# Dividing the attention by its row sums after the product instead of before the transpose

### What does this kernel compute?

```python
def _L0_conv_ref(x, t, wq, bq, wk, bk, wv, bv, wp, bp):
    q = jnp.einsum('bhwc,cd->bhwd', x, wq) + bq
    k = jnp.einsum('bhwc,cd->bhwd', x, wk) + bk
    v = jnp.einsum('bhwc,cd->bhwd', x, wv) + bv
    attn = jnp.einsum('bhwc,bHWc->bhwHW', q, k) * scale       # scale = 128 ** -0.5
    attn = jax.nn.softmax(attn.reshape(b, h, w, h * w), axis=-1).reshape(b, h, w, h, w)
    o = jnp.einsum('bhwHW,bHWc->bhwc', attn, v)
    return jnp.einsum('bhwc,cd->bhwd', o, wp) + bp + x

def _L1_conv_ref(x, gamma, beta, w_qkv, b_qkv, scale, w_out, b_out):
    h = group_norm(x.reshape(B, N, C), gamma, beta)            # 32 groups
    q, v, k = jnp.split(h @ w_qkv + b_qkv, 3, axis=-1)
    attn = jax.nn.softmax(scale * jnp.einsum('bnc,bmc->bnm', q, k), axis=-1)
    h = jnp.einsum('bnm,bmc->bnc', attn, v) @ w_out + b_out
    return h.reshape(B, H, W, C) + x
```

### What was edited?

For the first 60 tiles the exponentials go to the transpose undivided. When a group of four tiles is complete, VectorE takes the reciprocal of its 128 x 4 row sums at once. GpSimd's queue then writes them as one row of 512 to DRAM, and three slots later reads the row back into all 128 partitions. When the group's product is there, VectorE multiplies it by the spread reciprocals (`normed`, 128 x 512) and then adds bias and residual. In the first layer that is after the output weights. The last four tiles are normalised before the transpose, by VectorE instead of GpSimd.

```diff
+    LATE = len(groups) - 2
+    LATE_TILES = groups[LATE][0]
+    SPREAD_LAG = 3
+    closed_at = {m + tiles - 1: g for g, (m, tiles) in enumerate(groups[:LATE])}
+    spread_at = {n + SPREAD_LAG: g for n, g in closed_at.items()}
...
+        inv_rows = nc.dram_tensor("inv_rows", [LATE, COLS], F32).ap()
+        inv_all = [sb(f"inv_all{i}", [P, COLS]) for i in range(2)]
+        normed = [sb(f"normed{i}", [P, COLS]) for i in range(2)]
...
         def summed(g):
-            return freed(("z", g, 0)) if g < FIRST_GROUPS else (r_ready, g + 1 - FIRST_GROUPS)
+            return r_ready, g + 1
+
+        def scaled(g):
+            return freed(("z", g, 0)) if g < FIRST_GROUPS else (normed_ready, g + 1 - FIRST_GROUPS)
...
 # GpSimd, slot n
-                pool.wait_ge(inv_ready, n + 1)
-                pr = probs[n % PBUFS]
-                nc.gpsimd.tensor_scalar(pr[:], pr[:], inv_sum[:, n:n + 1], None, ALU.mult).then_inc(probs_ready, 1)
+                if n in spread_at:
+                    g = spread_at[n]
+                    if g >= 2:
+                        pool.wait_ge(*scaled(g - 2))
+                    pool.wait_ge(inv_stored, 16 * (g + 1))
+                    pool.dma_start(inv_all[g % 2][:], inv_rows[g, :].partition_broadcast(P)
+                                   ).then_inc(inv_spread[g % 2], 16)
...
+                if n in closed_at:
+                    g = closed_at[n]
+                    pool.wait_ge(inv_ready, g + 1)
+                    pool.dma_start(inv_rows[g, :].rearrange("(t p) -> p t", p=P),
+                                   inv_sum[:, n + 1 - PER:n + 1], allow_slow_non_contiguous=True
+                                   ).then_inc(inv_stored, 16)
...
 # VectorE, finish_group
+                if g < LATE:
+                    dve.wait_ge(inv_spread[g % 2], 16 * (g // 2 + 1))
+                    nc.vector.tensor_tensor(normed[g % 2][:], product, inv_all[g % 2][:], ALU.mult
+                                            ).then_inc(scaled(g)[0], 1)
+                    dve.wait_ge(*scaled(g))
+                    product = normed[g % 2][:]
                 nc.vector.scalar_tensor_tensor(r[b][:, cols], product, bias, r[b][:, cols], ALU.add, ALU.add
-                                               ).then_inc(summed(g)[0], 1)
+                                               ).then_inc(r_ready, 1)
...
 # VectorE, slot n
-                if n < SLOTS:
+                if n in closed_at:
+                    cols = slice(n + 1 - PER, n + 1)
+                    dve.wait_ge(exp_ready, n + 1)
+                    nc.vector.reciprocal(inv_sum[:, cols], row_sum[:, cols]).then_inc(inv_ready, 1)
+                if LATE_TILES <= n < SLOTS:
                     dve.wait_ge(exp_ready, n + 1)
                     nc.vector.reciprocal(inv_sum[:, n:n + 1], row_sum[:, n:n + 1]).then_inc(inv_ready, 1)
+                    pr = probs[n % PBUFS]
+                    dve.wait_ge(inv_ready, LATE + n + 1 - LATE_TILES)
+                    nc.vector.tensor_scalar(pr[:], pr[:], inv_sum[:, n:n + 1], None, ALU.mult).then_inc(probs_ready, 1)
...
 # TensorE, slot n
-                    pe.wait_ge(probs_ready, m + 1)
+                    if m < LATE_TILES:
+                        pe.wait_ge(exp_ready, m + 1)
+                    else:
+                        pe.wait_ge(probs_ready, m + 1 - LATE_TILES)
...
-                            pe.wait_ge(*summed(g - 1))
+                            pe.wait_ge(*scaled(g - 1))
```

More of the change, by code:

```diff
@@ L254, in two_layers_of_attention @@
         probs_ready = sem("probs_ready")
+        inv_stored = sem("inv_stored")
+        inv_spread = [sem(f"inv_spread{i}") for i in range(2)]
+        normed_ready = sem("normed_ready")
         pT_ready = [sem(f"pT_ready{i}") for i in range(2)]
```

### What does the profiler show before the change?

How to read it: one execution, slowest core, us unless ns; L and a number is a source line. 1 busy time by engine, 2 the same in 40 slices (tenths; PEclk the granted TensorE clock), 3 DMA queues, 4 the chain that set the end, 5 groups by cost and what they waited for, 6 DMA issues and landing times.

```text
span 300.6 us, 4365 instructions
## 1 busy us (share of the span) xinstructions
PE 285.2 (95%) x1582; PEld 239.4 (80%) x1582; DVE 236.7 (79%) x411; ACT 190.4 (63%) x348; POOL 215.8 (72%) x99
## 2 busy tenths in 40 slices
PE   4968899999999998998999999899999999999995
PEld 3657788888888887885888888778888888888885
DVE  3658878787877899999877889999878687886642
ACT  3678676867857766555656765556657656766551
POOL 5399989797998879495685877647665766577730
PEclk9999999999999999999999999999999999999999
DMA  6100201010000000000000000001010101001012
GB/s 183 27 0 2 70 2 37 0 35 0 2 1 2 0 0 3 1 0 2 0 0 2 0 0 2 0 1 38 0 35 2 35 0 37 0 0 37 0 37 70
DMA packets 10708, 5.00 MB, mean 17 GB/s; under 512 B 1728, under 2 KB 10688, under 8 KB 10688
## 3 DMA queue, kind: packets, MB, share of 16 engines
q1 hardware_dynamic: 10480, 4.66, 5.6%
q10 hardware_dynamic: 144, 0.07, 0.1%
q0 software_dynamic: 64, 0.00, 0.0%
HBM read 2.63 MB, written 2.10 MB: 16 GB/s over the span
## 4 chain that ended last, share of the span: by engine, by line
PE 75%; DVE 13%; POOL 6%; ACT 3%; DMA 1%; issue 1%; ACTq 0%; DVEq 0%
PE y L815 24%; PE scores L775 23%; PE pT L790 14%; PE aux L752 6%; POOL probs L387 5%; DVE neg_max L654 3%; DVE pT_lo L667 2%; ACT probs L470 2%; PE aux L733 2%; PE aux L729 2%; PE aux L697 1%; DVE rstd L501 1%; DMA x_in<-in_x_dram 1%; PE scores L815 1%; POOL r_lo L371 1%; DVE wv_n L581 1%
## 5 line engine op out<-in xcount | busy, mean ns | idle before, releaser
L387 POOL TENSOR_SCALAR probs<-probs,inv_sum 128x1024 f32<-128x1024 f32 x64 | 182.5, 2854 | 70.0 <-DVE inv_sum L672 69.9
L654 DVE TENSOR_REDUCE neg_max<-scores 128x1 f32<-128x1024 f32 x64 | 78.0, 1218 | 22.6 <-PE scores L775 22.3
L667 DVE TENSOR_TENSOR pT_lo<-pT,pT_hi 128x512 fp32r<-128x512 f32 x128 | 81.8, 680 | 9.3 <-ACT pT_hi L464 9.3
L464 ACT ACTIVATE pT_hi<-pT 128x512 fp32r<-128x512 f32 x128 | 69.2, 595 | 18.7 <-PE pT L790 18.7
L470 ACT ACTIVATE probs<-scores,neg_max 128x1024 f32<-128x1024 f32 x64 | 71.9, 1124 | 9.3 <-DVE neg_max L654 9.2
L790 PE MATMUL pT<-ident,probs 128*128 128x128 f32 x512 | 66.7, 273 | 4.2 <-POOL probs L387 4.2
L790 PEld LDWEIGHTS pT<-ident,probs 128*128 128x128 f32 x512 | 59.0, 141 | 11.0 <-POOL probs L387 5.6
L815 PE MATMUL y<-pT_hi,v_hi 128*128 128x512 f32 (+1 forms) x128 | 54.6, 427 | 2.1 <-DVE r_lo L592 1.1
L775 PE MATMUL scores<-k_hi,q_hi 128*128 128x512 f32 x128 | 51.3, 401 | 0.1
L775 PE MATMUL scores<-k_lo,q_hi 128*128 128x512 f32 x128 | 50.4, 394 | 0.0
L775 PE MATMUL scores<-k_hi,q_lo 128*128 128x512 f32 x128 | 49.9, 390 | 0.0
(11 more groups left out here) (147 smaller groups left out, 292.3 us busy)
## 6 DMA issues: line engine op xcount, KB each, us to landing
x_in<-in_x_dram SPq DMA_DIRECT2D x8, 256.0 KB, 2.9
out_dram<-o_tok SPq DMA_DIRECT2D x7, 256.0 KB, 2.3
out_dram<-o_tok SPq DMA_DIRECT2D x2, 128.0 KB, 1.8
w_in<-in_L_conv_w_qkv_dram SPq DMA_DIRECT2D x1, 192.0 KB, 3.1
w_in<-in_L_conv_wq_dram ACTq DMA_DIRECT2D x1, 64.0 KB, 2.8
w_in<-in_L_conv_wk_dram SPq DMA_DIRECT2D x1, 64.0 KB, 3.5
w_in<-in_L_conv_wv_dram SPq DMA_DIRECT2D x1, 64.0 KB, 3.0
w_in<-in_L_conv_wp_dram SPq DMA_DIRECT2D x1, 64.0 KB, 2.7
```

The source lines that it names most:

```text
L387: nc.gpsimd.tensor_scalar(pr[:], pr[:], inv_sum[:, n:n + 1], None, ALU.mult).then_inc(probs_ready, 1)
L464: nc.scalar.activation(pT_hi[g % 2][:, PER * half:PER * (half + 1), P * q:P * (q + 1)], pT[half][:], ACT.Copy).then_inc(pT_hi_ready[half], 1)
L654: nc.vector.tensor_reduce(neg_max[:, n:n + 1], scores[n % 2][:], AX.X, ALU.max, negate=True).then_inc(max_ready, 1)
L667: nc.vector.tensor_tensor(pT_lo[g % 2][:, rows, cols], pT[half][:], pT_hi[g % 2][:, rows, cols].bitcast(F32), ALU.subtract).then_inc(pT_lo ...
```

### How long did it take before?

| | |
|---|---|
| time, median of 3 | 303.12 us (302.87 to 303.21) |
| profiled execution | 302.41 us, its span 300.6 us, granted clock 1.000 |
| busy in the span | TensorE 285.2 us, VectorE 236.7, GpSimd 215.8, ScalarE 190.4 |
| chain that ended last | TensorE 75%, VectorE 13%, GpSimd 6%, ScalarE 3% |
| row maximum, 128 x 1024 (VectorE, line 654) | 64 of 1218 ns |
| low part `pT_lo`, 128 x 512 (VectorE, line 667) | 128 of 680 ns |
| reciprocal, 128 x 1 (VectorE, line 672) | 64 of 161 ns |
| update of `r`, 128 x 512 (VectorE, line 605) | about 740 ns |

### What was expected?

The prediction took TensorE to bound the kernel almost everywhere. From 303.1 us it subtracted 3.8 us at the start and 2.6 us in the statistics stretches, giving 296.7 us, between 294.3 and 299.8 us.

### Did it help?

Change in run time: -2.5%.

| | before | after |
|---|---|---|
| time, median (lowest to highest) | 303.0 us (302.44 to 303.21) | 295.22 us (294.69 to 295.4) |
| profiled execution, its span | 302.41 us, 300.6 us | 294.69 us, 292.9 us |
| TensorE, VectorE, GpSimd busy | 285.2, 236.7, 215.8 us | 283.0, 236.9, 53.8 us |

The ratio is 0.9753, with a 95% interval of 0.973 to 0.9775; the medians differ by 7.8 us. The forecast was 296.7 us, between 294.3 and 299.8.

What follows compares the result with a forecast made beforehand.

Steps and rivals of the forecast that it cites:

- The start: 14 to 33 us: transposes wait for GpSimd products of 2.85 us; of 4.2 us room, 3.8 us is taken as gain.
- 0.4 us held back for ScalarE: 14 to 33 us: ScalarE, busy for 15.47 us, comes next and may keep a little of the 4.2 us room.
- The dense stretches: 33 to 108 us: TensorE is busy for all 75.00 us, so nothing taken from GpSimd there can move the end.
- The statistics stretches: 108 to 141 and 182 to 202 us: VectorE is full, TensorE lacks 3.9 us; relieving VectorE brings 2.6 us.
- about eight delays of 0.8 us: Statistics stretches: VectorE's small operations delayed at the start of GpSimd operations; these delays, 6 us, go away.
- The reciprocals and their wait: Statistics stretches: three reciprocals of four go away, with their wait for the exponentials; no size given.
- The price of the new parts: Statistics stretches: some four `normed` products at 0.68 us, 2.7 us; store and spread off the path, with nearly 30 us.
- the way to slower: Store and spread late or holding GpSimd's queue: `normed` waits 0.5 us at each of 15 groups, about 304 us; slower 0.07.
- The last four tiles: End of the kernel: they trade 2.85 us on GpSimd for less on VectorE, behind a dense TensorE, off the path.

### Why was the prediction right, and where its steps were off?

**The cause.** The change makes the kernel 7.8 us faster (303.0 to 295.22) because GpSimd's 64 products of 2.85 us are gone. With these products alone taken out of the old kernel, and nothing put in their place, it took 294.58 us against 302.16 beside it: 7.6 us, the whole gain. It has two halves by two mechanisms: at the start TensorE's transposes waited for the products, and in the stretches with the group statistics the products held up VectorE's small operations, for which TensorE then waited.

**The start.** The prediction said that in the first slots each transpose waits for a product, and took 3.8 of a possible 4.2 us for it. It measured 4.4 us in slots 0 to 9. GpSimd's products of 2.85 us and splits of 1.25 us stood back to back from 14.56 to 32.4 us in the old kernel's chain of waits. With the products and their reciprocals put back for the first eight tiles the changed kernel took 299.74 us (ratio to the old kernel 0.9905 instead of 0.9753), TensorE waited 4.2 us for them as before, and the gain of the start was 0.00. Mechanism right, term 0.6 us too small. The products alone gave 3.9 us, close to the term of 3.8. Another 0.5 us came from VectorE no longer taking a reciprocal and waiting for the exponentials in each slot (with these put back and no product the start gained 3.9), which the sum left out here. Of the 0.4 us held back for ScalarE, 0.36 us of idle TensorE did remain from 14 to 33 us, but in a wait for VectorE's `pT_lo`.

**The dense stretches.** The prediction said that nothing is won where TensorE has no gap. From slot 9 to 22 and from slot 48 to 60 the lead over the old kernel stayed at 4.86 and 7.62 us.

**The statistics stretches.** The prediction said that VectorE is full there, that GpSimd's product holds up its small operations, and took 2.6 us. Measured were 0.8 us in the first stretch and 2.0 in the second, 2.8 together. In the old kernel TensorE never waited there for a product, and with the products alone taken out these stretches gained 1.7 and 2.0 us. That GpSimd's product does this without being waited for was shown also by a product on a buffer that nobody reads, placed in these slots of the changed kernel: it took 303.45 us instead of 295.22, with small operations of 0.17 to 0.28 us stretched to 1.7 to 2.7. The term was within 0.2 us, in part by luck, since these steps behind it were off and cancelled:

- The prediction let about eight delays of 0.8 us, 6 us, go away. The old trace has eleven behind a product in these stretches and just after, of 0.7 to 0.9 us each, 8.6 us. They went, but GpSimd's splits and the new store's issue make delays of the same kind. In the first stretch `newton` took 1.21 us instead of 0.16, `wq_lo` 1.38 and `wk_lo` 2.14 instead of 0.34, about 3.9 us in all, and TensorE waited 1.7 us for `vb` behind the last two. That, and `normed` with 0.75 us, is why the first stretch, with 2.4 us to win, gave 0.8: without the transfers, and likewise without `normed`, it gave 1.5. In the second no split meets the weights, and TensorE is dense; it gave more than the 1.5 us of visible gaps, probably as the modelled ends of matmuls hide short ones.
- The reciprocals and their wait were named but had no number in the sum. With one reciprocal and its wait in every slot put back alone the kernel took 297.22 us, 2.0 more: 1.2 more in the two executions whose clock stayed up, 2.8 in the two in which it fell behind a longer wait of TensorE.

**The price of the new parts.** The prediction charged `normed` to VectorE in these stretches (2.7 us of its time) and the two transfers nowhere. Without `normed` the kernel took 294.02 us beside 302.16 of the old one (ratio 0.973), without the transfers 294.79 beside 302.48 (0.9746); the intervals tell neither from the 0.9753 of the full change. In the profiles each gained 0.75 us in the first statistics stretch and nothing elsewhere: `normed` by its time on VectorE, the transfers by the store's issue on GpSimd, which held up `wk_lo`. Landing was never the matter: 8.3 and 4.2 us at the median, with 17 to 32 us from the store's issue to `normed`. So the way to slower that was named, `normed` waiting for its spread in each group, occurred in no group.

**The last four tiles.** The prediction put their move from GpSimd to VectorE at nothing, and so it was: the lead was 7.6 us at slot 60, and the spans differ by 7.6 us.

**The balance.** In the profiles: products out of the old kernel +7.55 us (3.88, 1.71 and 1.96); the change in full +7.19 (4.43, 0.78 and 1.98). What fewer reciprocals give at the start, `normed` and the store take back in the first statistics stretch. Of the 1.4 us by which the gain exceeds the forecast, 0.6 lie at the start and 0.2 in the statistics stretches; another 0.4 is a lead that the profiled execution had before any of this, as its clock rose earlier, and that is not shown to come from the change.

### What carries over to other kernels?

An engine whose operations hold up another's costs twice: by those who wait for it (here 4.2 us at the start), and by those who merely run beside it (3.7 us in the statistics stretches). Look for small operations with several times their usual length and see what the other engine began just then. When work is moved off such an engine, look at what it still does: a split or the issue of a transfer in a full stretch can stand where the product stood, and should be given another slot or another queue. And add up a stretch from its gaps: from 33 us on to the first statistics GpSimd's busy time fell from 65.6 to 19.5 us, and where TensorE was dense nothing was won by it.

### What did the runs show of the hardware?

**VectorE beside GpSimd.** In the kernel before, eleven small operations of VectorE are delayed behind a GpSimd product. They end 1.1 to 1.5 us after its start, though it is shown with 2.85 us, and later ones in its span run at full speed. One of them, and one that ran freely 1.5 us later beside the same product:

```profile
113.58 0.96 DVE L563 TENSOR_SCALAR rstd<-guess 128x2 int32<-128x2 int32 x1
...
115.04 0.16 DVE L501 SCALAR_TENSOR_TENSOR rstd<-newton,rstd 128x2 f32<-128x2 f32 x1
```

```profile
113.39 2.87 POOL L387 TENSOR_SCALAR probs<-probs,inv_sum 128x1024 f32<-128x1024 f32 x1 [0.32 <-DVE inv_sum L672]
```

With the product on the buffer that nobody reads most delays were of this kind too, but three operations that came 1.1 to 2.0 us after a product's start were held to its end: `wk_hi` and `wv_n` until 133.72 and 133.79 us beside a product that ended at 133.64, and one of 0.23 us that took 0.86. Beside a split of 1.3 us (`v_lo`, `r_lo`) the delay lasts to the split's end. The row maximum and `pT_lo`, which read PSUM, took 1.2 and 0.68 us in both kernels and were not delayed. The Trainium skill, page "SBUF — State Buffer", section "Who interferes with whom", says that VectorE and GpSimd share one pair of ports, that whoever starts first holds it "for the whole instruction", and that a VectorE instruction with at most one SBUF input outside the two-port modes isn't concerned. The trace agrees on who is delayed: a reciprocal, with one input, took its usual 0.17 us at 0.2 us after a product's start. On how long it agrees for the splits and for those three operations, but not for the others beside a product, which were blocked for the first 1.1 to 1.5 of 2.85 us only. Why one operation gets through and another not stays open.

**TensorE's clock.** It was down at 1.2 GHz (granted clock 0.50 instead of 1.00) when the matmuls came back from a wait of 3.4 us, and likewise from one of 1.99 us, but not from the 1.7 us of the changed kernel. The fall then cost another 2.1 and 1.0 us. It is not the same in every execution: of the four with a reciprocal in every slot two kept a mean clock of 1.000. In the first microseconds the pace of the matmuls shows the clock too. They come 0.43 us apart where the granted clock is 0.50 and 0.23 us apart at 1.00; at the start of each execution they come 0.43 us apart, though the granted clock is given as 1.00 there, and the pace changes at 7.7 to 7.9 us in three of the profiles (that of the changed kernel, without `normed`, and the old kernel without products) and at 9.0 to 9.5 us in the other five. The old kernel's own profile is one of the five. At slot 0 the three are 0.34 to 0.43 us ahead of it, and the other four 0.13 to 0.41 us behind it.

**The store of single elements.** 2 KB, written as 512 elements of 4 bytes, took 8.0 to 9.6 us to land, twice as long as the 256 KB of the spread (4.2 us at the median). The Trainium skill, page "DMA: Bandwidth & Descriptors", section "Anatomy of one DMA — SWDGE (gpsimd) path", fits a transfer from GpSimd's queue with 2.0 us plus the bytes at 436 GB/s; by that the two would take an estimated 2.0 and 2.6 us. The measurement decides: here it is far off for the store of single elements. That the single elements are the reason was not tested.
